# Four graph layers on eight cores: exponentials, leaky step and inner relu in place in PSUM, layer 1's value copy and row terms on VectorE

**Profile.** How to read it: one execution, slowest core, us unless ns; L and a number is a source line. 1 busy time by engine, 2 the same in 40 slices (tenths; PEclk the granted TensorE clock), 3 DMA queues, 4 the chain that set the end, 5 groups by cost and what they waited for, 6 DMA issues and landing times.

```text
span 111.4 us, 2232 instructions; the slowest of 8 cores (108.3 to 111.4 us)
## 1 busy us (share of the span) xinstructions
PE 99.9 (90%) x654; PEld 89.0 (80%) x654; DVE 77.1 (69%) x317; ACT 80.8 (73%) x233; POOL 69.8 (63%) x95
## 2 busy tenths in 40 slices
PE   6869999999997999999999769799879999997970
PEld 6747798888876999999998546789779999986940
DVE  0440783997699875977479968577956724987990
ACT  4322429991999999999999779999699699950000
POOL 3235098068969899970399920392970799999410
PEclk9999999999999999999999999999999999999999
DMA  3879999600000000000000000000000000000026
GB/s 105 222 244 253 343 289 232 238 12 6 3 3 0 0 0 6 0 0 3 0 6 0 0 0 3 0 0 0 6 0 0 0 0 6 0 3 0 35 85 256
DMA packets 3435, 6.57 MB, mean 59 GB/s; under 512 B 480, under 2 KB 1504, under 8 KB 3424
## 3 DMA queue, kind: packets, MB, share of 16 engines
q1 hardware_dynamic: 3424, 6.44, 19.1%
HBM read 5.39 MB, written 1.05 MB: 58 GB/s over the span
## 4 chain that ended last, share of the span: by engine, by line
PE 37%; ACT 21%; DVE 15%; POOL 13%; DMA 5%; issue 5%; SPq 0%; DVEq 0%; ACTq 0%; POOLq 0%
PE psum L829 33%; DMA raw<-in_wqk_dram 5%; ACT tT L429 5%; POOL squares L380 4%; PE psum L825 4%; POOL rstd L391 3%; POOL xb L405 3%; DVE eb L793 3%; ACT H L422 2%; POOL squares L382 2%; ACT hidden_hi L465 2%; ACT ea L517 2%; DVE eb L776 2%; ACT raw L454 2%; DVE eb L789 2%
## 5 line engine op out<-in xcount | busy, mean ns | idle before, releaser
L297 POOL TENSOR_TENSOR rstd<-var,minus_half 128x2 f32<-128x2 f32 x12 | 8.6, 713 | 15.1 <-DVE var L604 9.1
L617 DVE TENSOR_TENSOR hT_lo<-psum,hT_hi 128x512 fp32r<-128x512 f32 x16 | 10.8, 686 | 5.1 <-ACT hT_hi L435 2.9
L829 PE MATMUL psum<-vy,eb 128*128 128x257 f32 x32 | 8.6, 392 | 2.2 <-DVE eb L793 1.7
L829 PE MATMUL psum<-hT_lo,pw_hi 128*128 128x256 f32 x32 | 9.3, 292 | 0.7 <-DVE hT_lo L617 0.7
L829 PE MATMUL psum<-pw_lo,hidden_hi 128*128 128x258 f32 x32 | 9.7, 303 | 0.0
L422 ACT ACTIVATE H<-XB,nmr,rstd 128x256 f32<-128x256 f32 x16 | 8.8, 600 | 1.0 <-DVE nmr L610 1.0
L829 PE MATMUL psum<-pw_hi,hidden_lo 128*128 128x258 f32 x32 | 9.1, 283 | 0.0
L829 PE MATMUL psum<-pw_hi,hidden_hi 128*128 128x258 f32 x32 | 9.0, 283 | 0.0
L829 PE MATMUL psum<-hT_hi,pw_hi 128*128 128x256 f32 x32 | 8.9, 279 | 0.0
L829 PE MATMUL psum<-hT_hi,pw_lo 128*128 128x256 f32 x32 | 8.9, 278 | 0.0
L825 PE MATMUL psum<-ident,H 128*128 128x128 f32 x48 | 7.8, 288 | 0.6 <-ACT H L573 0.6
(11 more groups left out here) (169 smaller groups left out, 375.7 us busy)
## 6 DMA issues: line engine op xcount, KB each, us to landing
XA<-in_x_dram SPq DMA_DIRECT2D x4, 256.0 KB, 7.5
raw<-in_w_dram SPq DMA_DIRECT2D x2, 512.0 KB, 11.5
out_dram<-XA SPq DMA_DIRECT2D x4, 256.0 KB, 2.2
raw<-in_wqk_dram SPq DMA_DIRECT2D x1, 513.0 KB, 7.1
raw<-in_wqk_dram SPq DMA_DIRECT2D x1, 512.0 KB, 6.1
adjT<-in_adjT_dram SPq DMA_DIRECT2D x4, 128.0 KB, 7.4
wv<-in_wv_dram SPq DMA_DIRECT2D x2, 256.0 KB, 6.6
adj<-in_adj_dram SPq DMA_DIRECT2D x1, 512.0 KB, 10.0
```

The source lines that it names most:

```text
L297: gp.tensor_tensor(rstd[g][:, :], var[g][:, :], minus_half[:, :], ALU.pow).then_inc(s_rstd[l], 1)
L617: v.tensor_tensor(hT_lo[g][:, :, :, :].rearrange("p c b n -> p (c b n)"), flat(g, A), hT_hi[g][:, :, :, :].bitcast(F32).rearrange("p c b n ...
L829: last = mm(dst, a, b, start=(i == 0), stop=(i == len(terms) - 1))
```

**Old kernel.**

| | before |
|---|---|
| time, median of 2 runs | 113.15 us |
| profiled execution: its own time / span of its slowest core | 113.14 us / 111.4 us |
| spans of the eight cores | 108.3 to 111.4 us |
| PE / PEld busy | 99.9 us (90%) / 89.0 us (80%) |
| ACT busy | 80.8 us (73%), 233 instructions |
| DVE busy | 77.1 us (69%), 317 instructions |
| POOL busy | 69.8 us (63%), 95 instructions |
| product of the layer 2 weights with adjT (DVE, L793) x4 | 3.8 us, 941 ns each |
| hidden_lo (DVE, L625) x8 | 6.4 us, 825 ns each |

**Task.**

```python
# layer 1
query, keyt, value = h @ Wq.T + bq, h @ Wk.T + bk, h @ Wv.T + bv
weight = adj * exp(query @ keyt.T)
x = x + (weight / sum(weight)) @ value
# layer 2
y = h @ w;  s = y @ a
A = tanh((s_i + s_j) / 8) * 8
A = where(A >= 0, A, 0.1 * A)
A = exp(A) * adj
x = x + (A / sum(A) * sum(adj)) @ h @ w
# layer 3
z = relu(hypergraph_conv(h, adj, W1, b1))       # 256 -> 512 features
x = x + hypergraph_conv(layer_norm(z) * gamma + beta, adj, W2, b2) + h
```

**Change tried.**

- exp1, tanh2 and exp2 write back into the PSUM region they read (weights(g)); p1 and a2 read it there.
- leaky goes from DVE (scalar_tensor_tensor, SBUF) to ACT as Prelu in place in PSUM.
- The row term r1 and the score column s2 go from ACT to DVE.
- Layer 1's value copy goes from ACT to DVE and adds the value bias; POOL's step xv is gone, and x2 subtracts XB instead of xb.
- The relu of layer 3's hidden layer is written in place in PSUM; the high part is then one Copy of 512 elements per half, the square and hidden_lo read PSUM, and hidden_lo also waits for the square.
- The constant columns of w32_p are written at ACT's start. The order of the steps on all four engines is new (the ORDER table, left out here; in it ACT has a step leaky and no v1 or s2, DVE has r1, v1 and s2 and no leaky, POOL has no xv).

```diff
+        def weights(g):
+
+            return both(g, SCORE, P)
+
-        hidden = [raw[g][:, 0:K * PAIR * P].rearrange("p (k b n) -> p k b n", k=K, b=PAIR) for g in range(NG)]
+
+        def hidden(h, g):
+
+            return flat(g, (B, A)[h]).rearrange("p (k b n) -> p k b n", k=2, b=PAIR)
...
-                if step == "xv":
-                    pool.wait_ge(s_rows, 16)
-                    pool.wait_ge(s_X[1], 2 * g + 2)
-                    gp.tensor_tensor(xb[g][:, :, :], XB[g][:, :, :], wide(bv_bc), ALU.add).then_inc(s_xv, 1)
...
-                for i, k in enumerate(ks):
-                    last = sc.activation(hidden[g][:, k, :, :], src[:, i, :, :], ACT.Relu, bias=b1_col[:, k:k + 1])
+                for i in range(2):
+                    k = 2 * h + i
+                    last = sc.activation(hidden(h, g)[:, i, :, :], hidden(h, g)[:, i, :, :], ACT.Relu, bias=b1_col[:, k:k + 1])
...
-                for i, k in enumerate(ks):
-                    last = sc.activation(hidden_hi[g % 2][:, k, :, :], src[:, i, :, :], ACT.Relu, bias=b1_col[:, k:k + 1])
-                last.then_inc(s_hid_hi[h], 1)
+                act.wait_ge(s_relu[h], g + 1)
+                sc.activation(hidden_hi[g % 2][:, 2 * h:2 * h + 2, :, :], hidden(h, g), ACT.Copy).then_inc(s_hid_hi[h], 1)
...
-                sc.activation(squares[g % 2][:, half, :, :], hidden[g][:, half, :, :], ACT.Square).then_inc(s_sq[h], 1)
+                sc.activation(squares[g % 2][:, 2 * h:2 * h + 2, :, :], hidden(h, g), ACT.Square).then_inc(s_sq[h], 1)
...
-                    sc.activation(r1[g][:, :], both(g, D, 1)[:, :, 0], ACT.Identity, bias=rconst[:, :]).then_inc(s_r1, 1)
...
-                        last = sc.activation(ea[g][:, b, :], both(g, SCORE, P)[:, b, :], ACT.Exp, bias=r1[g][:, b:b + 1])
+                        last = sc.activation(weights(g)[:, b, :], weights(g)[:, b, :], ACT.Exp, bias=r1[g][:, b:b + 1])
...
-                    sc.activation(vy[g][:, :, 0:D], both(g, 0, D), ACT.Copy).then_inc(s_v1, 1)
...
-                        last = sc.activation(s2[g][:, b:b + 1], both(g, D, 1)[:, b, :], ACT.Copy, scale=rstd[g][:, b:b + 1])
...
-                        last = sc.activation(ea[g][:, b, :], both(g, SCORE, P)[:, b, :], ACT.Tanh, bias=s2[g][:, b:b + 1])
+                        last = sc.activation(weights(g)[:, b, :], weights(g)[:, b, :], ACT.Tanh, bias=s2[g][:, b:b + 1])
...
+                if step == "leaky":
+                    act.wait_ge(s_tanh, g + 1)
+                    sc.activation(weights(g), weights(g), ACT.Prelu, alpha=0.1).then_inc(s_leaky, 1)
...
-                    sc.activation(ea[g][:, :, :], eb[g][:, :, :], ACT.Exp, scale=8.0).then_inc(s_e2, 1)
+                    sc.activation(weights(g), weights(g), ACT.Exp, scale=8.0).then_inc(s_e2, 1)
...
-                dve.wait_ge(s_relu[h], g + 1)
                 dve.wait_ge(s_hid_hi[h], g + 1)
+                dve.wait_ge(s_sq[h], g + 1)
                 half = slice(2 * h, 2 * h + 2)
-                v.tensor_tensor(hidden_lo[g % 2][:, half, :, :], hidden[g][:, half, :, :],
+                v.tensor_tensor(hidden_lo[g % 2][:, half, :, :], hidden(h, g),
...
+                if step == "r1":
+                    dve.wait_ge(s_vecs, 1)
+                    dve.wait_ge(s_V1_mm, g + 1)
+                    dve.wait_ge(s_S1_mm, g + 1)
+                    for b in range(PAIR):
+                        last = v.tensor_scalar(r1[g][:, b:b + 1], both(g, D, 1)[:, b, :], rconst[:, :], None, ALU.add)
+                    last.then_inc(s_r1, 1)
                 if step == "p1":
                     dve.wait_ge(s_e1, g + 1)
-                    v.tensor_tensor(eb[g][:, :, :], ea[g][:, :, :], adjT[g][:, :, :], ALU.mult).then_inc(s_p1, 1)
+                    v.tensor_tensor(eb[g][:, :, :], weights(g), adjT[g][:, :, :], ALU.mult).then_inc(s_p1, 1)
+                if step == "v1":
+                    dve.wait_ge(s_consts, VONES)
+                    dve.wait_ge(s_rows, 16)
+                    dve.wait_ge(s_e1, g + 1)
+                    v.tensor_tensor(vy[g][:, :, 0:D], both(g, 0, D), bv_bc.unsqueeze(1).broadcast_to([P, PAIR, D]), ALU.add
+                                    ).then_inc(s_v1, 1)
...
-                        v.scalar_tensor_tensor(XA[g][:, b, :], both(g, 0, D)[:, b, :], inv[g][:, b:b + 1], xb[g][:, b, :],
+                        v.scalar_tensor_tensor(XA[g][:, b, :], both(g, 0, D)[:, b, :], inv[g][:, b:b + 1], XB[g][:, b, :],
...
+                if step == "s2":
+                    dve.wait_ge(s_rstd[2], g + 1)
+                    dve.wait_ge(s_y_mm, g + 1)
+                    for b in range(PAIR):
+                        last = v.tensor_scalar(s2[g][:, b:b + 1], both(g, D, 1)[:, b, :], rstd[g][:, b:b + 1], None, ALU.mult)
+                    last.then_inc(s_s2, 1)
...
-                if step == "leaky":
-                    dve.wait_ge(s_tanh, g + 1)
-                    v.scalar_tensor_tensor(eb[g][:, :, :], ea[g][:, :, :], 0.1, ea[g][:, :, :], ALU.mult, ALU.max
-                                           ).then_inc(s_leaky, 1)
                 if step == "a2":
                     dve.wait_ge(s_e2, g + 1)
-                    v.tensor_tensor(eb[g][:, :, :], ea[g][:, :, :], adjT[g][:, :, :], ALU.mult).then_inc(s_a2, 1)
+                    v.tensor_tensor(eb[g][:, :, :], weights(g), adjT[g][:, :, :], ALU.mult).then_inc(s_a2, 1)
```

More of the change, by code:

```diff
@@ L23 @@
     "tensor": """
[L24 to L33, removed]
+        m0 turn0.0 gather0.0 vecs m1 project0_b.0 project0_a.0 turn0.1 turn0.2 turn0.3 turn_w.0 gather0.1 gather0.2
@@ new lines @@
+        gather0.3 project0_a.1 project0_b.1 project0_b.2 turn_w.1 project0_b.3 project0_a.2 project0_a.3 turn1.0
+        turn_w.2 gram.0 gram.1 turn_w.3 mix1.0 values1a.0 values1b.0 turn1.1 scores1.0 gram.2 gram.3 values1a.1
+        mix1.1 turn1.2 average1.0 turn1.3 scores1.1 values1b.1 mix1.2 turn2.0 bw2 scores1.2 values1a.2 values1b.2
+        average1.1 mix1.3 values1a.3 average1.2 hidden2.0 turn2.1 values1b.3 scores1.3 turn2.2 turn_s.0 hidden2.1
+        turn_s.1 average1.3 hidden2.2 average2.0 turn2.3 turn_s.2 average2.1 turn_D.0 turn_D.1 hidden2.3 average2.2
@@ L34 @@
+        turn_s.3 gather.0 gather.1 turn_D.2 first_0.0 first_1.0 first_0.1 average2.3 first_1.1 gather.2 second_b.0
+        second_a.0 turn_D.3 first_1.2 first_0.2 turn_sq.0 gather.3 second_a.1 turn_sq.1 first_0.3 first_1.3
+        second_b.1 second_b.2 turn_sq.2 second_a.2 second_a.3 turn_sq.3 scatter_b.0 second_b.3 scatter_a.0
+        scatter_a.1 scatter_a.2 scatter_b.1 scatter_b.2 scatter_a.3 scatter_b.3
     """,
     "vector": """
-        stats0.0 var0.0 lo0.0 has.0 binv.0 lo_m0 stats0.1 var0.1 stats0.2 var0.2 stats0.3 var0.3 out_vecs w0_b.0
@@ L37 @@
[L37 to L41, removed]
@@ L42 @@
-        scaleG.2 shift3.2 a2.3 x3.3 lo_h_0.1 lo_h_1.1 var3.3 scaleG.3 lo3.2 shift3.3 var_h_b.0 z_b.0 lo3.3 lo_h_0.2
-        lo_h_1.2 var_h_a.0 var_h_a.1 var_h_b.1 lo_h_1.3 z_a.0 lo_h_0.3 var_h_b.2 var_h_a.2 out_a.0 z_a.1 z_b.1 z_b.2
-        var_h_a.3 out_b.0 z_a.2 z_a.3 var_h_b.3 out_a.1 out_a.2 z_b.3 out_b.1 out_b.2 out_a.3 out_b.3
+        stats0.0 var0.0 lo0.0 has.0 lo_m0 binv.0 stats0.1 has.1 var0.1 stats0.2 var0.2 stats0.3 var0.3 w0_b.0 w0_a.0
+        lo_m1 out_vecs wmax.0 lo0.1 lo0.2 lo0.3 wa binv.1 soft.0 x1.0 w0_a.1 w0_b.1 var1.0 asum wmax.1 w0_b.2 w0_b.3
@@ new lines @@
+        shift1.0 soft.1 x1.1 w0_a.2 w0_a.3 var1.1 wmax.2 lo1.0 wmax.3 has.2 has.3 shift1.1 soft.2 soft.3 x1.2 binv.2
+        binv.3 x1.3 var1.2 lo1.1 r1.0 var1.3 shift1.2 p1.0 shift1.3 v1.0 deg.0 x2.0 lo1.2 lo1.3 r1.1 deg.1 deg.2
+        p1.1 v1.1 lo2.0 out_bw2 r1.2 p1.2 v1.2 x2.1 x2.2 lo2.1 s2.0 r1.3 p1.3 v1.3 s2.1 lo2.2 a2.0 x2.3 s2.2 a2.1
+        x3.0 x3.1 lo2.3 var3.0 scaleG.0 scaleG.1 var3.1 shift3.0 a2.2 s2.3 shift3.1 deg.3 x3.2 lo3.0 lo3.1 var3.2
+        a2.3 scaleG.2 shift3.2 lo_h_0.0 lo_h_1.0 x3.3 lo3.2 var3.3 shift3.3 lo_h_0.1 scaleG.3 lo_h_1.1 lo3.3
@@ L45 @@
+        var_h_a.0 var_h_a.1 var_h_b.0 z_a.0 z_a.1 lo_h_1.2 lo_h_0.2 lo_h_1.3 var_h_b.1 lo_h_0.3 z_b.0 var_h_b.2
+        var_h_a.2 z_b.1 z_b.2 var_h_a.3 out_b.0 z_a.2 z_a.3 var_h_b.3 out_a.0 out_a.1 out_a.2 z_b.3 out_b.1 out_b.2
+        out_a.3 out_b.3
     """,
     "scalar": """
-        norm0.0 hi0.0 hi_wv0 hi_m0 gathered0.0 hi_m1 norm0.1 norm0.2 norm0.3 hi_wv1 hi0.1 hi0.2 hi0.3 gathered0.1
-        exp0.0 gathered0.2 hi_w2 gathered0.3 sq1.0 exp0.1 norm1.0 sq1.1 hi_w31 hi1.0 exp0.2 gram_out.0 exp0.3
@@ L49 @@
[L49 to L53, removed]
@@ L54 @@
-        square_1.1 hi3.3 hi_h_1.2 relu_0.2 hi_h_0.2 square_1.2 square_0.2 relu_1.3 hi_h_1.3 relu_0.3 hi_h_0.3
-        square_0.3 square_1.3
+        norm0.0 hi0.0 hi_m0 hi_wv0 gathered0.0 hi_m1 norm0.1 norm0.2 norm0.3 hi0.1 hi0.2 hi0.3 exp0.0 gathered0.1
+        gathered0.2 gathered0.3 hi_w2 hi_wv1 sq1.0 exp0.1 hi_w31 norm1.0 sq1.1 hi1.0 gram_out.0 exp0.2 exp0.3 u1.0
```

(69 more changed lines are left out.)

**Estimate beforehand.** The matrix engine (PE) sets the pace through most of the kernel; ACT's lighter load fills three quarters of PE's 3.75 us idle from 54 to 82 us: 113.15 - 2.8 = 110.3 us, range 108.0 to 113.0.

**After the run.** New time over old: 0.9645, so faster.

| | before | changed |
|---|---|---|
| time, median | 112.61 us (10 runs) | 108.52 us (11 runs) |
| ratio to before, 95% interval | | 0.9645 [0.9597, 0.9693] |
| spans of the eight cores, profiled execution | 108.3 to 111.4 us | 103.2 to 107.0 us |
| span of core 1 | 109.6 us | 106.4 us |
| ACT busy, slowest core | 80.8 us | 76.1 us |

The kernel is 3.6% faster, about 4.0 us. In some executions one or more cores show a lower granted clock and the time is some per cent longer; the ratios leave these out. The slowest core of the two profiles is not the same one and not at the same granted clock in every stretch, so core 1, at clock 1.00 in both, is compared. First the kernel before, core 1: length of the stretch, then busy us and instructions of PE, PEld, DVE, ACT and POOL, the granted clock, and two columns of the DMA.

A forecast was written before the change was run, and what follows sets the result against it.

The forecast's parts named there:

- what fills PE's idle time: 54 to 82 us: some 4 of ACT's 5.5 us saved fills three quarters of PE's 3.75 us idle, 2.8 us.
- two terms: ACT's savings: 1.7 us for the 1-element row term, called s2, and 1.1 us for the score column.
- leaky and the in-place products: leaky leaves DVE (four times 0.71 us); adjT products take 0.41 us with a PSUM operand instead of 1.97 us.
- the round trip to DVE inside layer 2's chain: Layer 2: ACT waited 2.2 us on DVE; the trip becomes one inside ACT, Prelu adding 1.7 us there.
- the wrong neighbour: The SBUF-only product with adjT was said to take 1.97 us beside POOL's bias addition.
- Priced too low: s2: ACT: moving s2 away was entered as 1.7 us less of ACT's time.
- VectorE: About 2 us lighter: leaky gone, products shorter, against new 512-element copies (four near 0.69 us) and small columns near 2.5 us.
- The tail: After 96 us: none of the changed steps apart from the last hidden_lo, so given no gain.
- The way to slower: Layer 3: hidden layer holds its bank longer; 0.6 us more wait in each of four groups gives 115.5 us; slower 0.08.

**Why the prediction was right in direction and size, and which steps of it missed.**

**Where and how much.** The forecast was 110.3 us (108.0 to 113.0), faster by 2.8 us, gained from 54 to 82 us. Measured are 108.52 us and 4.0 us. The stretch is right: at full clock PE makes 192 or 193 matmuls there instead of 173 to 175, and has no lead before it (302 against 309 on core 1). That the size came near is in part luck: the steps below missed in both directions.

**The main cause.** The time comes from three moves together with an order of steps made for them. Put back alone in the changed kernel, each loses most or all of the gain. With the score column s2 of layer 2 (eight 1-element instructions) back on ACT, 3.8% are lost (ratio to before 1.003 instead of 0.9645). With the hidden layer of layer 3 copied in two passes into SBUF again, 3.5% are lost (1.000). With layer 1's row term and value copy on ACT and its bias on POOL again, 2.5% are lost (0.990). The first and third loss arise before the last group's layer 3: POOL's unbroken work at the end starts 2.4 and 2.0 us later than in the changed kernel, and the span of core 1 grows by 2.6 and 2.0 us. The second arises inside that work: POOL's additions take 21.9 instead of 18.4 us beside subtractions that read SBUF alone. The three add up to far more than the 3.6% gained, so they are not shares of it: each engine works down one list, and a step that comes late takes the rest with it. The new operations in the old order gain nothing (1.008), the old operations in the new order lose 4.5%. Both mixed orders and the places of the steps put back are mine, so how much a carefully made order could win back stays open.

**The step that was mis-sized: what fills PE's idle time.** The sum took 5.5 us from ACT, put some 4 us of it after 54 us, and let it fill three quarters of the 3.75 us in which PE idled from 54 to 82 us. ACT did lose 5.1 us on core 1 (80.8 to 75.7 us), but three of the four value copies and of the four row terms stand before 54 us there, as does one of the four pairs of s2. By the rows for each step about 2.4 us fall after it. PE's idle time in the stretch fell by 1.34 us, not by 2.8. The rest of the gain there is work done in less busy time: 8.6% more columns in 5.5% more busy time. PE's busy time as a bound thus left that part out. (The names of two terms are swapped in the sum: the 1.7 us are the score column's, the 1.1 us the row term's.)

**The step that failed: leaky and the in-place products.** The prediction counted on the round trip to DVE inside layer 2's chain going away (2.2 us of waits) and on products that need no longer read SBUF alone. With exponentials and tanh back in SBUF and leaky back on DVE the changed kernel takes 109.0 us, ratio 0.966 against 0.9645; with only the exponentials back in SBUF, 0.962. Prelu and the in-place exponentials make no difference that these runs can tell; their intervals are 1.0 to 1.3% to either side. The stretch itself was real before, and likely on the path: with the two POOL instructions beside it cut short, the kernel before gets 1.3% faster. But the changed kernel makes those two low parts at other times, so that even a product from SBUF takes 0.42 to 0.86 us in it. The prediction also named the wrong neighbour: the products of 2.0 us stood beside POOL's 1024-element low parts. POOL's bias addition stretches a product too, but less (to 1.09 us in the kernel before with the low parts cut short).

**Priced too low: s2.** It entered the sum as 1.7 us of ACT's time. Its price is where it stands. It needs PE's result, and PE's next transposes need it; on ACT it waits its turn between passes of other groups, and PE's weight loads waited 3.6 us for it, against 0.7 us when DVE made it.

**VectorE.** The prediction made it about 2 us lighter, where the terms it lists come to about 1.3 us. Measured are 2.7 us (77.1 to 74.4). It left out that the subtraction hidden_lo shortens as well, from 6.4 to 5.4 us in all, once it reads PSUM. This, and what it spares POOL, is where the trace puts the loss when the hidden layer goes back to SBUF.

**The tail.** The prediction gave it nothing. The last hidden_lo started 2.5 us earlier on core 1 (95.2 against 97.7 us) and the core ended 3.2 us earlier, so the tail itself adds 0.7 us at most.

**The way to slower** that was named, a bank held until high part, square and low part have read it in series, did not come about: with the hidden layer in PSUM the subtraction takes 0.68 us every time, with it in SBUF up to 1.77 us beside POOL's work, and ACT needs one 0.60 us pass instead of two of 0.48 us. In this order of steps, holding the bank costs less than leaving it.

**What to carry to other kernels.**

Price a step by what waits for it and what it waits for, not by its own length: eight instructions of 0.26 us cost 4 us on the engine whose list was full. When an edit comes with a new order of steps, test operations and order apart and together; here each half alone was worth nothing. For a DVE instruction with both inputs in SBUF, look at what POOL does in the same microseconds. Where the two seldom meet, as with the products here, a PSUM operand is worth nothing that these runs show. Where POOL works without a pause, as with the subtractions here, it spared POOL 3.5 us.

**What the runs showed of the hardware.**

- A DVE instruction with both inputs in SBUF is stretched while POOL works there, 0.42 to 2.00 us at 256 elements and 0.68 to 1.77 us at 512, and POOL's additions grow too (1.30 to 1.76 us). With one input in PSUM none of 16 such products and subtractions on core 1 of the changed kernel was (0.41 to 0.43 us and 0.68 to 0.69 us). The Trainium skill, SBUF — State Buffer, section "SBUF: two separate sides", says that the pair of ports which a DVE operation with two SBUF inputs shares with GpSimd is an exclusive lock: whichever starts first has it for the whole instruction, and the other waits. The trace agrees: the product that started at 55.94 us beside a POOL instruction ending at 57.66 us ended at 57.94 us, and the addition that POOL started at 93.29 us, after DVE's subtraction at 93.23 us, took 1.76 us.
- ACT is slightly quicker when two kinds of its instructions write back to PSUM: Exp on 128x128 went from 364 to 336 ns (362 ns with only its destination put back), the relu of 256 elements from 477 to 455 ns. The Exp of 256 elements shows no difference (403 ns into SBUF, 402 ns in PSUM). The Trainium skill, ScalarE: Activation LUTs, section "Step-by-step: what each stage is for", calls PSUM the lower-latency destination; the first two rows agree, the third does not show it.
- Prelu on 256 elements took 396 ns, an exponential of the same size 402 ns, and the profile shows a single table load of 1.28 us for the whole kernel, before and after.
